# Two weight-wide maxima passed across partitions by DMA instead of TensorE in a GNN kernel

### What does this kernel compute?

```python
x1 = einsum(softmax(score(Q, K)), V)                  # per node
attn_out = segment_sum(x1[dst] * x1[src], dst)
h = layernorm(x + attn_out @ O_w + O_b, ln1_w, ln1_b)
ffn = relu(h @ f1_w + f1_b) @ f2_w + f2_b
h = layernorm(h + ffn, ln2_w, ln2_b)
gi, gh = h @ gru_w_ih + gru_b_ih, h @ gru_w_hh + gru_b_hh
r, z = sigmoid(gi_r + gh_r), sigmoid(gi_z + gh_z)
n = tanh(gi_n + r * gh_n)
x = layernorm(x + (1 - z) * n + z * h)
...
h = x @ W                                             # second layer
e = exp(-leaky_relu((h @ a[:256])[src] + (h @ a[256:])[dst]))
x = layernorm(x + relu(segment_sum(e * h[dst], src) / segment_sum(e, src)))
```

### Which lines change?

The turn by TensorE is replaced by two transfers: the column of 128 maxima is written to a small tensor in DRAM, and read back broadcast to all partitions, so that each holds all 128. SyncE issues both, and waits for the first before the second. For the first weights it does so at the end of the counting stage, behind the loads of the first rows and ahead of the last store of `agg`; for the GRU weights after the load of `agg` for group 1. VectorE takes the first scale before its list of steps begins, and no longer after four multiplies. `weigh_gru` is now the beginning of `fold`, and the whole of it stands where `weigh_gru` stood; the second scale is taken after the second row of the second norm.

```diff
--- before.py
+++ after.py
@@ class UpdateWeights
...
-    def widen_span(self, nc, dve, i):
-
-        dve.wait_ge(self.weighed, (self.F1_WEIGHED, self.F1_WEIGHED + 4 + 2 * KC)[i])
-        nc.vector.tensor_scalar((self.f1_span, self.gru_span)[i], self.ident, 0.0, self.largest[:, i:i + 1], ALU.mult,
-                                ALU.add).then_inc(self.span_wide[i], 1)
-
-    def turn_span(self, nc, pe, i, bank):
-
-        pe.wait_ge(self.span_wide[i], 1)
-        nc.tensor.matmul(bank, (self.f1_span, self.gru_span)[i], self.ident, start=True, stop=True).then_inc(self.span_turned[i], 1)
-
-    def scale_of(self, nc, dve, i, bank):
-
-        dve.wait_ge(self.span_turned[i], 1)
+    def pass_span(self, nc, sp, i):
+
+        sp.wait_ge(self.weighed, (self.F1_WEIGHED, self.F1_WEIGHED + 4 + 2 * KC)[i])
+        with nc.allow_non_contiguous_dma("one value per partition, once"):
+            sp.dma_start(self.spans[i].unsqueeze(1), self.largest[:, i:i + 1]).then_inc(self.span_out[i], 16)
+        sp.wait_ge(self.span_out[i], 16)
+        sp.dma_start((self.f1_span, self.gru_span)[i], self.spans[i].partition_broadcast(P)).then_inc(self.span_in[i], 16)
+
+    def scale_of(self, nc, dve, i):
+
+        dve.wait_ge(self.span_in[i], 16)
         back, there = self.scale[:, i, 0:1], self.scale[:, i, 1:2]
-        nc.vector.tensor_reduce(back, bank, AX.X, ALU.max).then_inc(self.scaled[i], 1)
+        nc.vector.tensor_reduce(back, (self.f1_span, self.gru_span)[i], AX.X, ALU.max).then_inc(self.scaled[i], 1)
         dve.wait_ge(self.scaled[i], 1)
...
     def fold(self, nc, dve):
 
+        self.weigh_gru(nc, dve)
         scale = SPAN / W_NORM ** 2
...
@@ update_rows
         def first_weights(dve):
             weights.bound_turned(nc, dve)
             weights.weigh_f1(nc, dve)
-            weights.widen_span(nc, dve, 0)
 
         prefetch["first_weights"] = first_weights
+        prefetch["first_span"] = lambda sp: weights.pass_span(nc, sp, 0)
         prefetch["rows"] = first_rows
...
@@ update_rows, sync
             sp.wait_ge(turned["attn"], upto(0, GROUP - 1))
             load(agt[:], agg, 1, message_in)
+            weights.pass_span(nc, sp, 1)
             sp.wait_ge(attn_ready, upto(1, GROUP - 1))
...
@@ update_rows, tensor
-            weights.turn_span(nc, pe, 0, hf[:, 3, 0:P])
             for g, what, n in in_order(UPDATE_TENSOR):
...
-                    if (g, n) == (0, 2 * FC - 1):
-                        pe.wait_ge(weights.scaled[1], 1)
                     half_matmul(g, what, n, weights.f1_parts, m * P, h1p, half, f1_summed)
...
-                    if (g, n) == (0, 1):
-                        weights.turn_span(nc, pe, 1, hf[:, 3, 0:P])
                     rows_matmul(g, what, n, gT, weights.f2, FC, D, f2_summed)
...
@@ update_rows, vector
+            weights.scale_of(nc, dve, 0)
             rows_done = 0
             for g, what, n in in_order(UPDATE_VECTOR):
                 if what == "mult":
-                    if (g, n) == (0, FIRST_MULTS):
-                        weights.scale_of(nc, dve, 0, hf[:, 3, 0:P])
...
                     if (g, n) == (0, GROUP - 1):
-                        weights.weigh_gru(nc, dve)
-                        weights.widen_span(nc, dve, 1)
+                        weights.fold(nc, dve)
                 elif what == "low1":
-                    if (g, n) == (0, 1):
-                        weights.scale_of(nc, dve, 1, hf[:, 3, 0:P])
                     low_parts(g, 0, n, h1T, h1p)
...
                     normalise(g, 1, n, h2[:, n, :], h2[:, n, :], h2_ready)
                     if (g, n) == (0, 1):
+                        weights.scale_of(nc, dve, 1)
                         weights.scale_hidden_bias(nc, dve)
-                        weights.fold(nc, dve)
                         weights.make_low(nc, dve, 1)
...
@@ count_and_sum, sync
                 prefetch["rows"](sp)
+                prefetch["first_span"](sp)
                 sp.wait_ge(sums_ready[0], (TILES + 1) // 2)
                 sp.dma_start(agg[(TILES - 1) * P:TILES * P, :], sums[:, 0, :]).then_inc(sums_stored[0], 16)
...
@@ build
+    spans = [nc.dram_tensor(f"weights_span{i}", [P], F32, kind="Internal").ap() for i in range(2)]
...
```

More of the change, by code:

```diff
@@ L148, with __init__ @@
     FIRST_WORDS = KC * D + 4 * D + 4 * KC + KC * D_FFN + FC + 8 * KC + 32
-    def __init__(self, nc, kit, tmp, w, ident):
+    def __init__(self, nc, kit, tmp, w, spans):
         def sb(name, shape, dt=F32):
             return tmp.enter_context(nc.sbuf_tensor(name, shape, dt))
-        self.w, self.ident = w, ident
+        self.w, self.spans = w, spans
         self.wo, self.rows, self.norms = sb("wo", [P, KC, D]), sb("rows", [P, 4, D]), sb("norms", [P, 2, 2, KC])
@@ L165, in __init__ @@
         self.bounded, self.weighed = kit.sem("turned_bounded"), kit.sem("weights_weighed")
-        self.span_wide = [kit.sem(f"span{i}_widened") for i in range(2)]
-        self.span_turned = [kit.sem(f"span{i}_turned") for i in range(2)]
+        self.span_out = [kit.sem(f"span{i}_out") for i in range(2)]
+        self.span_in = [kit.sem(f"span{i}_in") for i in range(2)]
         self.scaled, self.high = ([kit.sem(f"weights{i}_{s}") for i in range(2)] for s in ("scaled", "high"))
@@ L662, with update_rows @@
 TURN_AT, SUM_AT, HALF_AT = ({s: i for i, s in enumerate(steps)} for steps in (TURNS, SUMS, HALVES))
-def update_rows(nc, kit, c, w, x, x1, agg, xmid_out, table_out, over, st_kept, flagged, norm_sems, prefetch):
+def update_rows(nc, kit, c, w, x, x1, agg, xmid_out, table_out, over, st_kept, flagged, norm_sems, prefetch, spans):
     with ExitStack() as tmp:
@@ L676, in ps @@
             return tmp.enter_context(nc.psum_tensor(name, shape, F32))
-        weights = UpdateWeights(nc, kit, tmp, w, c["ident"][:])
+        weights = UpdateWeights(nc, kit, tmp, w, spans)
         h1p = sb("u_h1T_parts", [P, 2, KC, GROUP * P], F16)
@@ L994, in vector @@
             dve.wait_ge(over, 1)
-            FIRST_MULTS = 4
             def sum_and_stats(g, which, n, dst, in0, in1, count):
@@ L2293, in build @@
                 held.close()
-                updating = update_rows(nc, k, c, w, a["x"], x1, agg, xmid, table, over, st_kept, flagged, norm_sems, prefetch)
+                updating = update_rows(nc, k, c, w, a["x"], x1, agg, xmid, table, over, st_kept, flagged, norm_sems, prefetch,
+                                       spans)
                 weighing = weigh_and_sum(nc, k, c, a["src"], a["dst"], table, counts, sums, xmid, out, st_kept, flagged, norm_sems,
```

### What did one profiled run look like?

One profiled execution on the slowest core, in us unless ns is written; L12 is line 12 of the kernel. 1 busy time (PEld: TensorE's weight loads), 2 busy tenths in 40 slices (PEclk: granted clock), 3 DMA queues, 4 the chain that ended last, 5 costly groups with the idle time before them and its releaser, 6 DMA issues.

```text
span 2260.1 us, 46833 instructions
## 1 busy us (share of the span) xinstructions
PE 2185.7 (97%) x16463; PEld 1599.6 (71%) x16463; DVE 1930.4 (85%) x2895; ACT 1173.4 (52%) x2120; POOL 736.3 (33%) x740
## 2 busy tenths in 40 slices
PE   7999969999999999989999999799999999999998
PEld 5777745555555555556777776688888888888887
DVE  8999987777777777779898887799989897989896
ACT  2444435555555555536666666676646453636362
POOL 5999941111111111034544453452202020202020
PEclk9999989999999999999999999899999999999999
DMA  2111123333333333351225211576566555555652
GB/s 84 47 46 46 37 76 147 149 132 132 133 144 150 137 132 132 141 198 34 80 69 144 83 50 40 125 149 122 124 112 128 108 128 96 113 124 116 118 115 63
DMA packets 416744, 243.09 MB, mean 108 GB/s; under 512 B 333872, under 2 KB 408368, under 8 KB 410320
## 3 DMA queue, kind: packets, MB, share of 16 engines
q1 hardware_dynamic: 408336, 231.40, 37.3%
q10 hardware_dynamic: 7056, 6.43, 0.8%
q0 software_dynamic: 1200, 3.28, 0.5%
HBM read 48.25 MB, written 112.48 MB: 71 GB/s over the span
## 4 chain that ended last, share of the span: by engine, by line
PE 81%; DVE 3%; issue 1%; ACT 0%; POOL 0%; DMA 0%; POOLq 0%; ACTq 0%; DVEq 0%
PE b_pagg L1733 23%; PE d_acc L2221 12%; PE d_acc L2223 12%; PE d_acc L2222 12%; PE u_hf L816 7%; PE u_mo L798 7%; PE b_pcounts L1744 6%; PE u_tp L787 2%; PE u_tp L865 1%; PE d_acc L2209 0%; DMA e_pair<-in_pairs,e_idx_now 0%; DVE u_h L1011 0%; DVE u_stats L1002 0%; DVE d_weights L2011 0%; DVE u_h L1000 0%
## 5 line engine op out<-in xcount | busy, mean ns | idle before, releaser
L2221 PE MATMUL d_acc<-d_rows_high,d_weights_high 128*128 128x258 f16 x2401 | 657.8, 274 | 9.2 <-DVE d_weights_low L2019 6.3
L2223 PE MATMUL d_acc<-d_rows_high,d_weights_low 128*128 128x258 f16 x2401 | 657.0, 274 | 0.0
L2222 PE MATMUL d_acc<-d_rows_low,d_weights_high 128*128 128x258 f16 x2401 | 656.8, 274 | 0.0
L1733 PE MATMUL b_pagg<-x_parts,b_counts 128*128 128x512 f16 x2401 | 581.5, 379 | 0.0
L1772 ACT CAST b_counts<-b_pcounts 128x784 f16<-128x784 f32 x392 | 318.4, 812 | 295.9 <-PE b_pcounts L1744 292.9
L2105 ACT CAST d_weights_high<-d_weights 128x1792 f16<-128x1792 f32 (+1 forms) x175 | 289.1, 1655 | 325.2 <-DVE d_weights L2011 187.7
L2011 DVE SCALAR_TENSOR_TENSOR d_weights<-d_s_exp,d_t_cap,d_counts 128x896 f32<-128x896 f16 (+1 forms) x343 | 403.4, 1216 | 3.9 <-issue 2.6
L2019 DVE TENSOR_TENSOR d_weights_low<-d_weights,d_weights_high 128x1792 f16<-128x1792 f32 (+1 forms) x175 | 360.2, 2059 | 49.6 <-ACT d_weights_high L2105 32.4
L1317 DVE TENSOR_TENSOR b_lo_hot<-b_nodes,b_ends 128x1024 bf16<-128x1024 f16 x392 | 273.4, 697 | 115.3 <-PE b_pcounts L1744 112.6
L1733 PEld LDWEIGHTS b_pagg<-x_parts,b_counts 128*128 128x128 f16 x2401 | 214.1, 98 | 193.8 <-issue 1.1
L2221 PEld LDWEIGHTS d_acc<-d_rows_high,d_weights_high 128*128 128x128 f16 x2401 | 235.1, 98 | 40.1 <-issue 10.1
(11 more groups left out here) (228 smaller groups left out, 2874.8 us busy)
## 6 DMA issues: line engine op xcount, KB each, us to landing
edge_counts<-b_counts SPq DMA_DIRECT2D x49, 1568.0 KB, 5.2
node_table<-u_table SPq DMA_DIRECT2D x7, 903.0 KB, 4.6
qx<-in_x SPq DMA_DIRECT2D x49, 128.0 KB, 2.0
x_table<-x_tile ACTq DMA_DIRECT2D x49, 128.0 KB, 1.7
agg<-b_sums SPq DMA_DIRECT2D x49, 128.0 KB, 4.3
u_x<-x_table SPq DMA_DIRECT2D x7, 896.0 KB, 5.0
u_agg<-agg SPq DMA_DIRECT2D x7, 896.0 KB, 7.2
u_nodes<-in_x SPq DMA_DIRECT2D x7, 896.0 KB, 5.0
```

The lines of the kernel that those rows point to most:

```text
L1733: last = nc.tensor.matmul(pagg[:, o, :], c16[:, o, hi, :], x1_parts[:, hi].rearrange("p m d -> p (m d)"), start=(hi == 0), stop=(hi == TIL ...
L2221: nc.tensor.matmul(acc[:, r, 0:HT], a, high[:, t, :], start=(t == 0), stop=False)
L2222: nc.tensor.matmul(acc[:, r, 0:HT], a, low[:, t, :], start=False, stop=False)
L2223: return nc.tensor.matmul(acc[:, r, 0:HT], b, high[:, t, :], start=False, stop=(t == TILES - 1))
```

### How fast was the old version?

| what | value |
|---|---|
| time, median of 3 runs | 2262.01 us (2261.48 to 2265.25) |
| time of the profiled execution | 2262.01 us |
| span of its profile | 2260.1 us |
| TensorE busy | 2185.7 us (97%) |
| VectorE busy | 1930.4 us (85%) |
| ScalarE busy | 1173.4 us (52%) |
| GpSimd busy | 736.3 us (33%) |
| TensorE's share of the chain that ended last | 81% |

### What was expected?

The prediction took the update stage's entry, where TensorE waits on in-order VectorE, as the bound. First span 4.2 plus second span and fold 1.8 gave +6 us: 2268 us, 2262 to 2273 in 8 cases of 10; slower 0.61, faster 0.10.

### Did it help?

Change in run time: +0.85%.

| | before | after |
|---|---|---|
| time, median | 2261.97 us (2261.48 to 2265.25) | 2280.86 us (2279.04 to 2284.07) |
| ratio to before | | 1.0085, 95% interval 1.0074 to 1.0096 |
| span of the profile | 2260.1 us | 2279.3 us |

The kernel became 18.9 us slower; 6 us were forecast, and the time lies outside the range of 2262 to 2273 us. Of 39 executions of the changed kernel on record 38 took 2278.6 to 2284.9 us, and one, at a granted clock of 0.82 where the others had 0.98, took 4301.3 us and enters no number here. The busy times hardly moved; these are the lines of the page after.

The account below looks back on a forecast made before the run.

Parts of the forecast that it names:

- time lost at the entry stays lost: Node-update entry, first of seven groups: TensorE waits on in-order VectorE there; later groups keep TensorE busy, so nothing is recovered.
- the write of the first maximum lands with the row loads ahead of it, at 986 us: First span: its write queues behind row loads issued until 977.3 us and lands at 986, like the last agg store.
- the read back takes 2.2 us: First span: the read back takes as long as the last agg store, 2.2 us, and ends at 988.2 us.
- 4.7 us were forecast for the later start of the multiplies: Update entry: first multiply at about 988.9 instead of 984.16 us, after the 0.7 us scale chain; 0.5 us returns.
- the write is late because it queues behind the row loads: First span: SyncE reaches the new transfers only after the row loads, and the write queues behind them.
- the moved fold: First group: 4.9 us of VectorE now ahead of multiplies and low parts that TensorE waits for; net +1.8 us.
- The forecast exchange of holes: First group: fold delays work ahead; f2 row after the old 3.88 us wait starts 3 us later, its matmuls regain most of 1.5.
- passing the second maximum is free: Second span, GRU weights: its transfers land before the scale is wanted, so they add no time.

### Why was the prediction wrong, and what in it was right?

The main cause of the measured +18.9 us is that the scale of the first weights comes late: the write of 128 values to DRAM and the read back, which follow each other, take 13.5 and 3.5 us, and VectorE stands still for 10.57 us at the entry of the update stage waiting for them, with the first multiplies of the stage behind it. The multiplies start 11.1 us later against the end of the counting stage. With the first maximum passed by TensorE again and the rest of the change kept, the kernel took 2267.61 us, 4.0 us above the kernel before; by the traces 12.5 us came back ahead of the last stage (2.0 of them ahead of the update) and 3.1 us in it. With VectorE of the kernel before held for 11.3 us at the same place and no transfer at all, it took 2276.45 us, 13.7 us more. So the wait is enough to make most of the loss, and it is passed on whole.

- **That time lost at the entry stays lost, as later groups keep TensorE busy: right.** From the first gate matmul of group 0 to the first product of the last stage the shift stayed at 14.8 us. The artificial hold of 11.3 us even cost 13.7 us.
- **That the write of the first maximum lands with the row loads ahead of it, at 986 us: wrong, and this is the step that failed.** The forecast priced the write of 128 single values like a store of 128 KB behind the same loads, which was issued only at 983.87 us and let SyncE go on 2.2 us later. The write landed at 992.91 us; 2.0 us of that are an earlier drift, so it was 4.9 us dearer than forecast. The loads had landed by 987.5 us, and from then on no packet moved for 5.4 us until SyncE was released; behind the last packet of the 128 KB store that took 0.6 us. By itself, in an empty queue, such a write took 6.7 us in the changed kernel and 7.4 to 7.8 us in four other runs. What fills the 5 to 6 us without a packet no trace shows. The page DMA: Bandwidth & Descriptors of the Trainium skill says, in its rules for kernel authors, that a non-contiguous last dimension becomes one descriptor per element, which is the form of this write; the trace agrees, with 144 packets under 512 B for the 128 values. Its section Anatomy of one DMA gives a fixed cost of about 2.0 us for a transfer issued from GpSimd; this one was issued from SyncE, and its measured 6.7 us decide here.
- **That the read back takes 2.2 us: too small.** It took 3.6 us to VectorE's start, 1.4 us more. Together the two terms miss 6.3 us: 4.7 us were forecast for the later start of the multiplies, 11.1 were measured.
- **That the write is late because it queues behind the row loads: half of it.** With the write issued ahead of them it landed 5.7 us earlier against the end of the counting stage, but the kernel took 2282.48 us, no less than the change. The write still needed 11.4 us, the loads behind it fell to 31 GB/s, and the read went behind them and took 9.1 us.
- **That the moved fold (4.9 us of VectorE that weigh the last projection) costs 1.8 us net: right in mechanism, and about right in size.** The trace of the change shows 1.7 us between the first multiply and the first gate matmul; the move alone, with both maxima by TensorE, cost 3.3 us (2.8 us in the trace). The forecast exchange of holes came out: a new one of 4.8 us ahead of the second row of the second feed-forward product, the old one down from 3.88 to 1.44 us, and the matmuls behind it at 1.97 instead of 3.39 us.
- **That passing the second maximum is free: right.** Nobody waited for its two transfers (6.7 us for the write, 5.1 us for the read).
- **What the forecast had no term for: 6.1 us outside the entry.** In the last stage 4.1 us were lost. Ahead of the second pass of its loop TensorE had nothing to execute for 5.89 us, 2.93 us before the change, which is 3.0 us. Behind it the granted clock was 0.79 and then 0.86 in two stretches of 10 us, between the two levels of 1.2 and 2.4 GHz, and from the start of the second pass to the last product it took 454.8 us instead of 452.8, 2.0 us more; the first pass without the stall was 0.9 us shorter. One matmul more at the head of the update stage, read by nobody, brought the stall to 3.16 us and the kernel to 2277.32 us, 14.5 instead of 18.9 us above the kernel before. That one instruction more in TensorE's program ahead of the loop sets this stall is shown by that run, and a late stage does not: with VectorE held the last stage began 13 us late, and the stall stayed at 2.9 us. The transfers say what the stall holds: two pieces on a queue of instructions in each of the three kernels with the long one, one in each of the five with the short one. The page Runtime: NRT & Kernel Launch of the Trainium skill, section Instruction fetch mechanics, says that a taken branch whose target is outside the pages at hand forces a fetch by DMA before the engine goes on, and that these pages are 16 KB blocks of the program; a stall at a loop's jump with one or two such transfers in it, depending on what lies ahead of the loop, agrees with it. That the position of the loop in its blocks decides between one and two is argued, not shown.
- **The other 2.0 us come ahead of the entry, and the forecast had nothing for them either.** There the counting stage's first matmul starts at 313.50 instead of 311.88 us, behind a longer gap of GpSimd of the same kind, idle time in which it waited for nothing that the profile shows (8.9 us instead of 7.4). It was there in three of the four kernels that pass the first maximum by DMA and in none of the others; its cause stays open.

Taking the scale only where it is first needed, with the transfers as they are, brought the wait for the read from 10.57 to 0.82 us but the kernel only to 15.5 us above the kernel before: the first product with the first weights still came 6.3 us later than in the kernel before, ScalarE and VectorE waited in turn for the scale and for each other, and the last stage was 3.0 us longer still. So moving the wait does not undo the loss, as the scale itself stays late.

### What carries over to other kernels?

Passing one number per partition to all partitions through DRAM is two transfers in a row, and here the first of them alone took 6.7 to 7.8 us with nothing in its way and 11 to 14 us among large loads; a turn of 0.5 us on TensorE is hard to beat unless the first reader has some 17 us (13.5 + 3.5) of other work ahead of it. Price such a transfer from a row of the same shape, since bytes say nothing about it, and look for the in-order engine that will stand still for it, and what lies behind that wait. When a change shortens the program of an engine that runs loops later on, read the idle time at the loops' jumps in both traces before giving the difference to the work that was changed.

### What did the runs show of the hardware?

- A write of 128 values of 4 bytes, one per partition, to contiguous DRAM took 6.7 to 7.8 us with an empty queue, in five traces. Its 144 packets had moved 1.0 us after the issue; the rest, 5.6 us in the trace of the change, passed without a packet. With the write placed ahead of the 900 KB loads these fell to 31 GB/s where they otherwise ran at some 380, and their landing went from 7.0, 8.2 and 9.1 us to 12.9, 15.6 and 17.2 us.
- The stall of TensorE ahead of a loop's second pass was 2.9 to 3.2 us in five kernels and 5.9 to 6.7 us in three, with the same loop; one matmul in front of it, hundreds of microseconds earlier, decided between the two. The long stall held two transfers of the instruction queue q8, the short one a single one, in all eight traces. The granted clock fell to 0.76 to 0.90 behind or in each long stall (stretches of 10 us); it stayed at 1.00 at four of the five short ones and was 0.83 at the fifth.
- A wait of 11.3 us on VectorE, where TensorE depends on it and is full afterwards, cost the kernel 13.7 us.
